# Query-key score products on 32 rows of the array, two heads issued in pairs

**Profile.** The page is one execution under the profiler, slowest core; times in us unless marked ns, Lnnn a source line. Parts: engine busy times, 40 slices in busy tenths (PEclk is TensorE's granted clock), DMA queues, the critical chain, the costliest instruction groups (busy, mean ns, idle before and its releaser), DMA issues.

```text
span 546.9 us, 7685 instructions
## 1 busy us (share of the span) xinstructions
PE 421.6 (77%) x2170; PEld 298.5 (55%) x2174; DVE 303.1 (55%) x856; ACT 267.1 (49%) x458; POOL 96.2 (18%) x142
## 2 busy tenths in 40 slices
PE   1669899889797189668779898859966189999850
PEld 0547466556466189436445454549943146766630
DVE  3644667787777865653377667744564113442242
ACT  2125476556656365534377888644551034554310
POOL 6500100000000011047000000000104740500064
PEclk9999999898988589578799999975957779999995
DMA  8990000000000000001101111000000121311032
GB/s 189 351 318 12 1 0 1 0 0 0 0 1 0 0 2 1 2 24 53 35 19 40 36 32 31 20 16 0 0 1 24 53 73 45 83 40 40 27 80 72
DMA packets 33501, 23.51 MB, mean 43 GB/s; under 512 B 6792, under 2 KB 29232, under 8 KB 33472
## 3 DMA queue, kind: packets, MB, share of 16 engines
q1 hardware_dynamic: 30144, 18.31, 11.6%
q0 software_dynamic: 2272, 4.33, 2.7%
q10 hardware_dynamic: 1056, 0.52, 0.4%
HBM read 13.96 MB, written 9.18 MB: 42 GB/s over the span
## 4 chain that ended last, share of the span: by engine, by line
PE 38%; DVE 19%; issue 15%; ACT 9%; POOL 4%; DMA 2%; DVEq 1%; ACTq 0%; POOLq 0%; SPq 0%
PE pb L1106 31%; ACT early L490 6%; PE pb L1200 4%; DVE early L807 3%; POOL rows_scratch L389 3%; DVE el L1033 3%; DVE early L795 2%; PE pb L1341 2%; DVE k L802 2%; DVE kmove L785 1%; POOL x_sb L402 1%; DVE kneg L787 1%; ACT silu L591 1%; PE pb L1280 1%; DVE early L846 1%
## 5 line engine op out<-in xcount | busy, mean ns | idle before, releaser
L1106 PE MATMUL pb<-w,et 128*128 x184 | 93.5, 633 | 1.1 <-ACT et L583 1.1
L490 ACT ACTIVATE early<-s_all,kneg 128x1024 bf16<-128x1024 f32 (+1 forms) x64 | 73.6, 1150 | 19.1 <-DVE kneg L787 14.9
L1033 DVE TENSOR_TENSOR el<-silu,pb 128x512 f32<-128x512 f32 x46 | 31.4, 682 | 81.3 <-ACT silu L591 81.3
L1106 PE MATMUL pb<-qk,qs 128*128 128x512 f32 x128 | 64.1, 647 | 10.8 <-ACT el L470 9.8
L1106 PEld LDWEIGHTS pb<-w,el 128*128 128x128 f32 x368 | 46.3, 191 | 41.2 <-issue 41.2
L1106 PEld LDWEIGHTS pb<-v,et 128*128 128x128 f32 x512 | 66.9, 211 | 0.1
L1106 PE MATMUL pb<-v,et 128*128 128x33 f32 x512 | 66.9, 289 | 0.0
L1106 PE MATMUL pb<-w,el 128*128 x368 | 50.9, 281 | 13.8 <-ACT el L596 7.7
L1106 PEld LDWEIGHTS pb<-w,et 128*128 128x128 f32 x184 | 33.1, 200 | 28.1 <-issue 27.0
L1200 PE MATMUL pb<-ident,el 128*128 128x128 f32 x256 | 38.4, 302 | 10.6 <-issue 4.0
L1106 PEld LDWEIGHTS pb<-qk,qs 128*128 128x128 f32 x128 | 24.8, 204 | 39.0 <-issue 27.3
(11 more groups left out here) (215 smaller groups left out, 638.1 us busy)
## 6 DMA issues: line engine op xcount, KB each, us to landing
w<-in_L_ffn_w_e_dram SPq DMA_DIRECT2D x2, 2048.0 KB, 11.8
et<-rows_scratch SPq DMA_DIRECT2D x46, 64.0 KB, 1.9
y_scratch<-et SPq DMA_DIRECT2D x46, 64.0 KB, 1.5
rows_scratch<-et SPq DMA_DIRECT2D x2, 1024.0 KB, 13.1
x_sb<-in_L_attn_x_dram SPq DMA_DIRECT2D x2, 512.0 KB, 6.1
out_dram<-x SPq DMA_DIRECT2D x4, 256.0 KB, 2.8
rows_scratch<-et SPq DMA_DIRECT2D x2, 448.0 KB, 7.5
silu<-in_L_ffn_w_s_dram SPq DMA_DIRECT2D x2, 256.0 KB, 3.8
```

The lines of the kernel that those rows point to most:

```text
L490: act.activation(ajunk, s_all[:, t, :], ACT.Sign, bias=col(kneg, t * 4 + r), accum_out=col(kcount, t) if r == 3 else ksum[:]).then_inc(q[" ...
L1033: dve.tensor_tensor(gu_r[:, n % 2, :], silu[:, j % 3, :], bank_of(2 + n % 2), ALU.mult).then_inc(q["r_gu"], 1)
L1106: return pe.matmul(out, lhsT, rhs, start=start, stop=stop)
```

**Old kernel.**

| What | Value |
|---|---|
| Median of 3 runs | 553.77 us (548.83 to 561.19) |
| The profiled execution: time, span | 548.68 us, 546.9 us |
| TensorE matmuls busy | 421.6 us (77% of the span) |
| TensorE weight loads busy | 298.5 us (55%) |
| VectorE busy | 303.1 us (55%) |
| ScalarE busy | 267.1 us (49%) |
| GpSimd busy | 96.2 us (18%) |
| Mean granted clock of TensorE | 0.882 |
| Score matmuls, first to last start | 58.4 to 165.3 us |
| Busy from 55 to 166 us: TensorE, VectorE, ScalarE | 100.19, 84.58, 66.82 us |

**Task.**

```python
h = layernorm(x) * (1 + ca) + sa
# local head
scores = (h @ wq_l) @ (h @ wk_l).T * 32 ** -0.5        # 1024 x 1024 for each b
local_out = softmax(scores) @ (h @ wv_l)
# sparse head: only the 102 highest scores of each row stay
scores = (h @ wq_s) @ (h @ wk_s).T * 32 ** -0.5
kth = top_k(scores, 102)[..., -1:]
sparse_out = softmax(where(scores >= kth, scores, -1e9)) @ (h @ wv_s)
# then a memory head, a prediction head, the output projection,
# and a feed-forward part with 8 shared and 8 routed experts
```

**Patch.** The score products of both heads of one (tile, b) are issued together, alternating between the heads, with only the 32 partitions of a head's keys as the contraction. The separate call that made the local scores of the next tile's b = 0 ahead of time is gone, and so is the filling of `qs` with zeros.

```diff
@@ -359,8 +359,7 @@
             pool.wait_ge(q["s_hi"], 1)
             pool.tensor_tensor(w13sb[:, 1, :, :], w13s, w13sb[:, 0, :, :], ALU.subtract).then_inc(q["s_lo"], 1)
 
-            pool.memset(qs[:], 0.0).then_inc(q["qs0"], 1)
-            pool.wait_ge(q["qs0"], 1)
+            pool.wait_ge(q["s_lo"], 1)
             pool.wait_ge(q["a_qk"], NT + 2)
             with pool.Fori(0, NT) as i:
                 for b in range(B):
@@ -1178,22 +1177,19 @@
             pe.wait_ge(q["a_qk"], NT + 2)
             pe.wait_ge(q["a_ev"], 3 * NT + 6)
 
-            def local_scores(i, b):
+            def scores(i, b):
+
                 n = i * 2 + (b + 1)
                 pe.wait_ge(q["b_qs"], n + 2)
                 pe.wait_ge(q["b_el"], n + 1)
-                for half in range(2):
-                    keys = slice(NT * b + 4 * half, NT * b + 4 * half + 4)
-                    last = product(pb[0][:, half, :], qs[:, b, 0, :], qk[:, keys, :])
-                last.then_inc(q["b_sl"], 1)
-
-            def sparse_scores(i, b):
-                n = i * 2 + (b + 1)
                 pe.wait_ge(q["b_se"], n)
                 for half in range(2):
                     keys = slice(NT * b + 4 * half, NT * b + 4 * half + 4)
-                    last = product(pb[1][:, half, :], qs[:, b, 1, :], qk[:, keys, :])
-                last.then_inc(q["b_sc"], 1)
+                    for head in range(2):
+                        dims = slice(HD * (2 + head), HD * (3 + head))
+                        last = product(pb[head][:, half, :], qs[dims, b, head, :], qk[dims, keys, :])
+                        if half == 1:
+                            last.then_inc(q["b_sl" if head == 0 else "b_sc"], 1)
 
             def turn(banks, probs):
                 for c in range(NT):
@@ -1217,25 +1213,20 @@
                 pe.wait_ge(q["b_no"], n)
                 weighted(bank_of(6 + b), b, b, 0).then_inc(q["b_pv"], 1)
 
-            def tile(i, before=True, after=True):
-
-                sparse_scores(i, 0)
+            def tile(i, before=True):
+
+                scores(i, 0)
                 if before:
                     local_turn(i - 1, 1)
                     local_product(i - 1, 0)
-                local_scores(i, 1)
-                sparse_scores(i, 1)
+                scores(i, 1)
                 local_turn(i, 0)
                 if before:
                     local_product(i - 1, 1)
-                if after:
-                    local_scores(i + 1, 0)
-
-            local_scores(0, 0)
+
             tile(0, before=False)
-            with pe.Fori(1, NT - 1) as i:
+            with pe.Fori(1, NT) as i:
                 tile(i)
-            tile(NT - 1, after=False)
             local_turn(NT - 1, 1)
             for b in range(B):
                 local_product(NT - 1, b)
```

More of the change, by code:

```diff
@@ L203, in build @@
         a_xh a_tr a_hs a_pa a_qk a_gl a_pb a_ev mem_s mem_e mem_d
-        qs0 b_qs b_sl b_sc b_nm b_se b_sn b_el b_tr b_ev b_pv b_rl b_no
+        b_qs b_sl b_sc b_nm b_se b_sn b_el b_tr b_ev b_pv b_rl b_no
         k_abs k_cnt k_up k_u k_th k_y k_m1 k_r k_m2 thr_r k_good k_sum k_flag k_slow0 k_slow1
```

**Estimate beforehand.** The prediction took VectorE and ScalarE, passing work back and forth, as the bound. Of 2.4 + 1.1 = 3.5 us of waits for scores, some would be lost again: 553.8 - 2 = 552 us, range 545 to 560.

**After the run.** Change in run time: +3.1%.

The changed kernel took 569.26 us in the median (563.85 to 575.96, 4 runs), against 551.41 us for the kernel before in its 4 runs: a ratio of 1.031 with a 95% interval of 1.017 to 1.045. It is slower, by 1.7 to 4.5%. Single executions of one kernel differ by up to some 3%, with a lower granted clock in the longer ones, so a median here is taken over all runs of a kernel and a ratio over the undisturbed ones only. The profiled execution took 571.67 us, with a span of 569.9 us against 546.9 us.

The account below looks back on a forecast made before the run.

Parts of the forecast that it names:

- VectorE and ScalarE set the order of the work: Attention stage: TensorE looks fullest, but VectorE and ScalarE set the order; VectorE waits for score products only 2.4 and 1.1 us.
- The shorter score groups become idle time of TensorE, which costs nothing: Score products on TensorE: nearly all of up to 32 us saved lies beside the VectorE and ScalarE loop, becoming idle time.
- 3.5 us of waits for scores: VectorE's waits before local reduction (2.4 us) and sparse copy (1.1 us): all that can reach the end, some lost again.
- A score group of the kernel before runs 5.40 us: TensorE's scores for b = 1, beginning at 100.47 us: said to run 5.40 us, with VectorE coming at 105.42 us without waiting.
- The 7 us that it estimated for a group at the lower clock without overlap: Eight score records on TensorE: 7 us instead of 5.40 us if pairs do not overlap and the lower clock is granted.
- Up to half of the score time goes if the row groups work side by side: TensorE's score products, 64.1 us in 128 records: up to half, 32 us, is gone if both row groups really overlap.
- A slower time of about 570 us, by pairs that do not overlap and a TensorE that is idle more often: Strongest slower way, attention stage: lower clock, local scores over 2 us late in half of 16 passes; about 570 us.
- The chance of 0.09: Whole kernel: the chance given to a time slower by over 2%, beside 0.82 for within 2%.
- The zero fill and the lost lead of the local scores count for little: GpSimd's zero fill counts nothing; local scores no longer made ahead lose again some of the 3.5 us of waits.

**Why the prediction was wrong.**

- **The main cause.** With score products of 32 rows TensorE was granted 1.2 GHz instead of 2.4 GHz through nearly all of the attention stage (0.50 against 0.93 from 84 to 110 us), and kept it until 219 us. A pass on TensorE then takes 8.87 us, more than the 7.5 to 7.9 us at which VectorE and ScalarE had set the pace, and TensorE became the bound. The stage grew by 21.2 of the 23.0 us. With the new order kept and all 128 rows contracted again the kernel took 550.93 us, ratio 1.003 to before, at a clock of 0.94 from 110 to 137 us; with the old order kept and 32 rows contracted it took 574.25 us at 0.50.
- **VectorE and ScalarE set the order of the work: right for the kernel before from its fifth pass on.** With half of the score products contracting all 128 partitions and half of them 32, two passes at full clock showed it: score groups of 3.01 and 3.04 us instead of 3.67, and still passes of 7.5 and 7.9 us. In the first passes TensorE sets the pace, and there the shorter groups brought 0.3 to 0.4 us each (5.7 and 5.8 us against 6.1 us).
- **The shorter score groups become idle time of TensorE, which costs nothing: this is the step that failed.** The forecast took work away at the clock of before and put the clock at nothing in its sum. The first short group did leave more idle time, 2.62 us instead of 0.99, and in it the clock fell to 1.2 GHz. From 84 to 187 us there is no idle time at all: TensorE is busy 103 of 103 us, and VectorE, whose 3.5 us of waits for scores were counted as the most that could be won, waits 21.9 us for local scores instead.
- **A score group of the kernel before runs 5.40 us: misread.** That group, at 100.47 us, had met the low clock. The clock was 0.50 from 101 to 104 us, and at full clock a group takes 3.67 us. So the group that the forecast reckoned with was itself slowed by what its sum left out. The 7 us that it estimated for a group at the lower clock without overlap came near: 7.19 us were measured with 64 rows.
- **Up to half of the score time goes if the row groups work side by side: right.** At 1.2 GHz eight records take 3.79 us, where with 64 rows in every product, nothing overlapping, they took 7.19 us; at full clock it is 1.99 against 3.67 us. The Trainium skill, TensorEngine Tiling (Array Packing), Key Properties, says that different tiles can run their loads and matmuls in parallel, and these traces agree.
- **A slower time of about 570 us, by pairs that do not overlap and a TensorE that is idle more often: nearly the right time, by luck, for the way there was wrong in the main.** The pairs overlap. Idle time may have had a part where the clock first fell, in the 2.62 us of waiting, but it did not keep the clock down: TensorE was busy without a gap from 84 to 187 us at 0.50. Nor is a longer gap needed for the fall. With 64 rows in every product, the same 3.67 us of streaming and the same gap of 1.80 us as with all 128 rows, the clock fell in the second group (621.20 us). With each pair of products issued twice, so that a group streamed 3.70 us at full clock as before, it fell too (627.64 us). The chance of 0.09 was too small: in the kernel before the clock already fell to 0.87 in some stretches, and a change that makes TensorE do less should have had that priced.
- **The zero fill and the lost lead of the local scores count for little: right.** The fill is on GpSimd far ahead of its use; the new order with all 128 rows is at a ratio of 1.003 (0.998 to 1.007) to the kernel before.

The Trainium skill, TensorE: Matmul & The Clock Gate, Part 1, tells of a block that watches how busy the array is and gates its clock. The traces agree that there are two levels, 0.5 and 1.0, and that they matter. But busy in the sense of the profile does not settle it: from 84 to 187 us the engine had no gap, and it stayed at 1.2 GHz. What the runs show is that with other things equal the number of contracted rows made the difference. Why the rows matter stays open. The runs do not tell the number of rows from the share of zeros in the padding, nor from the change between products of fewer rows and products of 128 rows; the last alone does not force the low clock, since with half of the score products padded it was at 1.00 from 76 to 97 us.

**What to carry to other kernels.**

Before taking work off TensorE, look at its granted clock in that stage, and at what a lower clock would make of all the work there: a saving of half on one kind of product loses against a clock that halves everything, the untouched products too. A full contraction against zeros looks like waste, but here it went with a clock of 0.94, and from the fifth pass on it cost nothing, since the pass was bound elsewhere. If products contract fewer rows, look at the clock line of the page first, and do not trust a share of full-row products to hold it: with half of the score products on 128 rows the clock rose and fell, and the kernel was not seen to be faster than with none (574.71 us, 1.036 times the kernel before on its chip, against 569.26 us, 1.032 times).

**What was not expected of the hardware.**

- TensorE busy without a gap stayed at 1.2 GHz for over 100 us (27.00 of 27.00 us busy from 110 to 137 us, clock 0.50) with score products of 32 rows between turns and value products of 128 rows, and so it did with 64 rows. In the changed kernel it came back to full clock only about 219 us into the kernel, in the sparse tail that has no such products.
- Overlap of two row groups did not need alternating issue: with the four records of one head ahead of the four of the other in the program, the first of each head started 13 ns apart and the group took the same 3.79 us.
- In the profile the mean of a matmul record is no price for a product when row groups overlap: 1066 ns each, but 58.8 us together for 128, where 128 x 1066 ns would be 136 us.
